# Expert tiles of one expert and 256 rows beside pair tiles, in straight code

### What is the reference?

```python
def _L0_gnn_ref(feature, graph, weight, wq, wk):
    output = jnp.einsum('bni,io->bno', feature, weight)
    q = jnp.einsum('bni,io->bno', feature, wq)
    k = jnp.einsum('bni,io->bno', feature, wk)
    alpha = jnp.einsum('bno,bmo->bnm', q, k)
    alpha = jnp.maximum(alpha, 0.0) * (graph != 0).astype(alpha.dtype)
    alpha = jax.nn.softmax(alpha, axis=1)
    return jnp.einsum('bnm,bmo->bno', alpha, output)

def _L0_ffn_ref(x, Wg, W1, W2):
    ...
    logits = xf @ Wg
    topk_scores, topk_idx = jax.lax.top_k(logits, TOP_K)
    probs = jax.nn.softmax(topk_scores, axis=-1)
    combine = combine.at[jnp.arange(T)[:, None], topk_idx].add(probs)
    h = jax.nn.relu(jnp.einsum('td,edc->etc', xf, W1))
    y = jnp.einsum('etc,ecd->etd', h, W2)
    out = jnp.einsum('te,etd->td', combine, y)

x = x + _L0_gnn_ref(_layernorm(x, axis=-1), adj, ...)
x = x + _L0_ffn_ref(_layernorm(x, axis=-1), Wg, W1, W2)
```

### What was edited?

A tile now has either one expert for all of its 256 rows (25 a phase, tables FT and FY) or two units of 128 rows with an expert number each (10 pair tiles a phase, tables UT and UY): 35 tiles a phase. The first array holds each token by the lower of its two expert numbers and the second by the higher, and the gates are put in that order. One-expert tiles are loaded with one DMA, and their hidden products have 256 columns. All tiles are written out in straight code, and TensorE loads the expert numbers of the next tile between the two halves of the output products.

```diff
-    TILES = ((T + E * (P - 1)) // P + SUB - 1) // SUB
+    FULL = (T - (E - 1) * (ROWS - 1)) // ROWS
+    HALVES = -(-((T + (E - 1) * (P - 1)) // P - SUB * FULL) // SUB)
+    HU = SUB * HALVES
+    TILES = FULL + HALVES
     NT = 2 * TILES
...
+    HALVED = [EARLY + 3 + 2 * h + h // 2 for h in range(HALVES)]
...
+                if halved(n):
+                    for s in range(SUB):
+                        row = sp.value_load(UT[0:1, 1, f + s:f + s + 1], min_val=0, max_val=E * REGION - P)
+                        sp.dma_start(XF[:, q, s, :], sorted_x[c][bass.ds(row, P), :]).then_inc(tile_loaded[q], 16)
+                else:
+                    row = sp.value_load(FT[0:1, 1, f:f + 1], min_val=0, max_val=E * REGION - ROWS)
+                    src = sorted_x[c][bass.ds(row, ROWS), :].rearrange("(s p) n -> p s n", s=SUB)
+                    sp.dma_start(XF[:, q], src).then_inc(tile_loaded[q], 16)
...
+                dve.tensor_tensor(pair[:, :, 0:1], one, two, ALU.min).then_inc(index_float, 1)
+                dve.tensor_tensor(pair[:, :, 1:2], one, two, ALU.max).then_inc(index_float, 1)
+                for a, than in enumerate((ALU.is_le, ALU.is_gt, ALU.is_le)):
+                    dve.tensor_tensor(order[:, :, a:a + 1], one, two, than).then_inc(order_ready, 1)
...
+                for c in range(2):
+                    dve.tensor_tensor(gated[:, c, :, :], order[:, :, c:c + 2],
+                                      gates[:, :, c:c + 1].broadcast_to([P, JT, 2]), ALU.mult).then_inc(gate_steps, 1)
+                dve.wait_ge(gate_steps, n_g + 5)
+                dve.tensor_tensor(X2S[:, par, :, D + 1:D + 3], gated[:, 0, :, :], gated[:, 1, :, :],
+                                  ALU.add).then_inc(gate_steps, 1)
...
-            def steps(i, last=False):
-                es = [experts(EARLY + RING * i - 1)]
-                for q in range(RING):
-                    n = EARLY + RING * i + q
-                    es.append(experts(n))
-                    if not (last and q == RING - 1):
-                        used = i + EARLY // RING + (1 if q == RING - 1 else 0)
-                        rows_t(n + 1, (q + 1) % RING, 16 * SUB * (used + 1))
-                    hidden(n, q % 2, es[q + 1])
-                    expert_out(n - 1, 1 - q % 2, es[q])
-                return es[RING]
...
+            def experts(n):
+                f = entry(n)
+                if halved(n):
+                    return [pe.value_load(UT[0:1, 0, f + s:f + s + 1], min_val=0, max_val=E - 1) for s in range(SUB)]
+                return [pe.value_load(FT[0:1, 0, f:f + 1], min_val=0, max_val=E - 1)]
...
-            with pe.Fori(0, LATE) as i:
-                steps(i)
-            pe.wait_ge(factor_steps, N_TY[1])
-            with pe.Fori(LATE, LATE + SECOND - 1) as i:
-                steps(i)
-            expert_out(NT - 1, 1, steps(LATE + SECOND - 1, last=True))
+            for n in range(4, NT):
+                if n < NT - 1:
+                    rows_t(n + 1)
+                hidden(n, e)
+                out_half(n - 1, 0, before_e)
+                if n + 1 in (EARLY, TILES):
+                    pe.wait_ge(table_steps, N_FULL[(n + 1) // TILES])
+                if (n + 1) % TILES == HALVED[0]:
+                    pe.wait_ge(table_steps, N_HALF[(n + 1) // TILES])
+                after = experts(n + 1) if n < NT - 1 else None
+                out_half(n - 1, 1, before_e)
+                before_e, e = e, after
+            expert_out(NT - 1, before_e)
```

More of the change, by code:

```diff
@@ L70, in build_program, with halved, entry, loaded @@
     WIDE = D + META
-    TILES = ((T + E * (P - 1)) // P + SUB - 1) // SUB
+    FULL = (T - (E - 1) * (ROWS - 1)) // ROWS
+    HALVES = -(-((T + (E - 1) * (P - 1)) // P - SUB * FULL) // SUB)
+    HU = SUB * HALVES
+    TILES = FULL + HALVES
     NT = 2 * TILES
-    UNITS = SUB * TILES
-    EU = SUB * EARLY
     assert JT == 4 and KT == 4 and CT == 2 and E == 8 and B % 2 == 0
[L76 to L81, removed]
+    assert (T - 2 * N - (E - 1) * (ROWS - 1)) // ROWS >= EARLY == 2 * RING
+    HALVED = [EARLY + 3 + 2 * h + h // 2 for h in range(HALVES)]
+    assert HALVED[-1] < TILES - 1 and HALVES % 2 == 0 and HU % 5 == 0
+    def halved(n):
+        return n % TILES in HALVED
+    def entry(n):
+        c, t = divmod(n, TILES)
+        before = sum(h < t for h in HALVED)
+        return c * HU + SUB * before if halved(n) else c * FULL + t - before
+    def loaded(n):
+        return sum(16 * SUB if halved(m) else 16 for m in range(n % RING, n + 1, RING))
+    ENTRIES = max(FULL, HU)
     sorted_x = [nc.dram_tensor(f"sorted_x{c}", [E * REGION, WIDE], F32).ap() for c in range(2)]
@@ L142, in build_program @@
         tixf = sb("tixf", [P, JT, 2], F32)
+        pair = sb("pair", [P, JT, 2], F32)
+        order = sb("order", [P, JT, 3], F32)
+        gates = sb("gates", [P, JT, 2], F32)
+        gated = sb("gated", [P, 2, JT, 2], F32)
         OH = sb("OH", [P, JT, GROUPS], F16)
@@ L164, in build_program @@
         tmpee = sb("tmpee", [P, GROUPS, GROUPS], F32)
[L165 to L169, removed]
+        entry_iota = sb("entry_iota", [P, ENTRIES], F32)
+        tex, tst, trow, valid = [sb(f"entry{a}", [P, ENTRIES], F32) for a in range(4)]
+        first_rows = sb("first_rows", [P, 3, 2], F32)
+        FT = sb("FT", [P, 2, 2 * FULL], I32)
+        FY = sb("FY", [P, 2 * FULL], F32)
+        UT = sb("UT", [P, 2, 2 * HU], I32)
+        UY = sb("UY", [P, 2 * HU], F32)
         padrow = sb("padrow", [P, GROUPS], I32)
@@ L323, in build_program @@
         YB = [[ACC[2], ACC[3]], [MT, RB]]
[L325 to L328, removed]
+        past, pastn = [WM[:, :, :, :].rearrange("p a k n -> p (a k n)").bitcast(F32)[
+            :, a * ENTRIES * GROUPS:(a + 1) * ENTRIES * GROUPS] for a in range(2)]
         pads = [ADJ[:, 0:3 * WIDE].bitcast(F32).rearrange("p (e n) -> p e n", e=3),
@@ L337, in build_program @@
         N_EARLY = 15
[L338 to L341, removed]
+        N_COUNTS = N_EARLY + 10
+        N_F0 = N_COUNTS + 13
+        N_H0 = N_F0 + 25
+        N_F1 = N_H0 + 13
+        N_H1 = N_F1 + 25
+        N_FULL = [N_F0, N_F1]
+        N_HALF = [N_H0, N_H1]
+        N_EARLY_FY = 7
+        N_FACTORS = N_EARLY_FY + 10
         block = ctx.enter_context(nc.Block())
@@ L456, in _ @@
             for c in range(2):
[L457 to L462, removed]
-                    for q in range(RING):
[L464 to L471, removed]
+                for n in range(max(EARLY, c * TILES), (c + 1) * TILES):
+                    if n in (EARLY, TILES):
+                        sp.wait_ge(table_steps, N_FULL[c])
+                        settle(sp)
+                    if n == c * TILES + HALVED[0]:
+                        sp.wait_ge(table_steps, N_HALF[c])
+                        sp.wait_ge(pads_scattered[c], E * 16)
+                        settle(sp)
+                    load_tile(n)
         @block.gpsimd
@@ L601, in _ @@
             scatter(B - 1, 1)
-            for n in range(1, EARLY):
+            for n in range(1, NT):
+                if n == TILES:
+                    for q in range(RING):
+                        pool.wait_ge(y_added[q], 16 * SUB * len(range(q, TILES, RING)))
                 add_rows(n, n % RING)
[L604 to L612, removed]
-            for q in range(RING):
[L615 to L627, removed]
+                if n == EARLY // 2:
+                    pool.wait_ge(table_steps, N_COUNTS)
+                    pool.wait_ge(pad_tokens, 3)
+                if n == TILES + EARLY // 2:
+                    pool.wait_ge(pad_tokens, 6)
+                c, t = divmod(n, TILES)
+                if EARLY // 2 <= t < EARLY:
+                    for e in range(2 * t - EARLY, 2 * t - EARLY + 2):
+                        pad(c, e)
+            for q in range(RING):
+                pool.wait_ge(y_added[q], 16 * SUB * len(range(q, NT, RING)))
         @block.scalar
@@ L778, in _ @@
             result(2, 2, 0)
[L780 to L784, removed]
-            def steps(i, last=False):
[L787 to L792, removed]
-                steps(i)
-            steps(NT // RING - 3, last=True)
-            result(NT - 1, RING - 1, 1)
+            for n in range(4, NT):
+                if n < NT - 1:
+                    rows_high(n + 1, 1 - n % 2)
+                hidden(n, n % 2)
+                result(n - 1, (n - 1) % RING, 1 - n % 2)
+            result(NT - 1, (NT - 1) % RING, (NT - 1) % 2)
         @block.vector
@@ L827, in route @@
                 dve.tensor_copy(tixf[:, :, :], tix[:, :, 0:2]).then_inc(index_float, 1)
-                dve.wait_ge(index_float, r + 1)
+                dve.wait_ge(index_float, 3 * r + 1)
+                one, two = tixf[:, :, 0:1], tixf[:, :, 1:2]
+                dve.tensor_tensor(pair[:, :, 0:1], one, two, ALU.min).then_inc(index_float, 1)
+                dve.tensor_tensor(pair[:, :, 1:2], one, two, ALU.max).then_inc(index_float, 1)
```

(145 more changed lines are left out.)

204 lines of the change are left out of this document (81 added, 123 removed).

### Where does the old version spend its time?

The page is one execution under the profiler, slowest core; times in us unless marked ns, Lnnn a source line. Parts: engine busy times, 40 slices in busy tenths (PEclk is TensorE's granted clock), DMA queues, the critical chain, the costliest instruction groups (busy, mean ns, idle before and its releaser), DMA issues.

```text
span 1394.4 us, 29369 instructions
## 1 busy us (share of the span) xinstructions
PE 1294.9 (93%) x9152; PEld 757.1 (54%) x9153; DVE 803.6 (58%) x2088; ACT 515.8 (37%) x910; POOL 503.8 (36%) x540
## 2 busy tenths in 40 slices
PE   6979999999999999999999988899998999989995
PEld 3435444544554455445444466666666666666663
DVE  5647667766776777677667758743333333333331
ACT  3425434543454345435533332232333223322331
POOL 1010442244224413441343167543343345344343
PEclk9999999999999999999999999999999999999998
DMA  7202543354335334532433168767676677767665
GB/s 241 62 32 90 183 168 107 93 184 147 106 113 182 126 106 134 179 126 85 158 142 104 45 216 172 171 134 142 123 144 131 135 141 189 141 132 138 135 126 73
DMA packets 121717, 186.61 MB, mean 134 GB/s; under 512 B 43328, under 2 KB 47424, under 8 KB 121664
## 3 DMA queue, kind: packets, MB, share of 16 engines
q1 hardware_dynamic: 89408, 109.22, 25.9%
q0 software_dynamic: 32256, 76.70, 25.8%
HBM read 84.03 MB, written 93.45 MB: 127 GB/s over the span
## 4 chain that ended last, share of the span: by engine, by line
PE 66%; DVE 15%; issue 8%; ACT 6%; POOL 3%; DMA 0%; DVEq 0%; POOLq 0%
PE ACC L1335 52%; PE TX L1412 5%; ACT PR L711 3%; PE MT L1335 3%; PE RB L1335 3%; DVE bs L806 3%; DVE RL L1149 2%; PE TX L1363 2%; DVE PR L1163 2%; DVE X2T L882 1%; POOL rs L517 1%; ACT EX L708 1%; ACT XN L646 1%; DVE srs L1159 1%; DVE sbias L1152 1%
## 5 line engine op out<-in xcount | busy, mean ns | idle before, releaser
L1335 PE MATMUL ACC<-XN,W1H 128*128 128x128 f16 x2304 | 256.4, 228 | 1.0 <-DVE XN L941 0.6
L1335 PE MATMUL ACC<-XN,W1L 128*128 128x128 f16 x1152 | 237.0, 225 | 0.0
L549 POOL DMA_INDIRECT sorted_x<-X2S,slot x128 | 125.1, 977 | 243.0 <-DVE X2S L865 194.6
L1335 PEld LDWEIGHTS ACC<-XN,W1H 128*128 x2304 | 164.7, 101 | 34.3 <-issue 1.9
L1335 PE MATMUL ACC<-VV,PR 128*128 128x512 f16 x768 | 176.3, 380 | 0.7 <-DVE VV L1189 0.4
L591 POOL DMA_INDIRECT out_dram<-XTL,token x72 | 113.9, 1582 | 171.3 <-DVE XTL L1253 151.3
L591 POOL DMA_INDIRECT out_dram<-XTH,token x72 | 114.6, 1591 | 131.1 <-DVE XTH L1253 111.8
L1335 PE MATMUL ACC<-XTH,WM 128*128 128x512 f16 x512 | 156.2, 382 | 3.9 <-DVE WM L935 3.9
L1335 PE MATMUL ACC<-WV,XTH 128*128 128x512 f16 x512 | 152.3, 379 | 0.0
L1335 PE MATMUL ACC<-TT,XTH 128*128 128x512 f16 x512 | 152.3, 379 | 0.0
L1221 DVE SCALAR_TENSOR_TENSOR RL<-ACC,RL 128x512 f16<-128x512 f32 x72 | 49.7, 690 | 165.6 <-ACT RL L752 165.6
(11 more groups left out here) (220 smaller groups left out, 2182.3 us busy)
## 6 DMA issues: line engine op xcount, KB each, us to landing
XBUF<-sorted_x SPq DMA_DIRECT2D x144, 264.0 KB, 3.6
XBUF<-in_x_dram SPq DMA_DIRECT2D x16, 1024.0 KB, 5.4
ADJ<-in_adj_dram SPq DMA_DIRECT2D x16, 1024.0 KB, 5.1
out_dram<-XBUF SPq DMA_DIRECT2D x16, 1024.0 KB, 4.4
wraw<-in_L_ffn_W_dram SPq DMA_DIRECT2D x16, 512.0 KB, 6.1
sorted_x<-X2S,slot POOLq DMA_INDIRECT x128
out_dram<-XTH,token POOLq DMA_INDIRECT x72, 5.9
out_dram<-XTL,token POOLq DMA_INDIRECT x72
```

The costliest lines, as they stand in the source:

```text
L549: pool.indirect_dma_start(out=sorted_x[c], out_offset=bass.IndirectOffsetOnAxis(ap=slot[:, par, j, c:c + 1], axis=0), in_=X2S[:, par, j, : ...
L1335: last = pe.matmul(bank, left(a, k), right(c, k), start=(k == 0 and n == 0), stop=(k == whole - 1 and n == 2))
```

### How fast was the old version?

| | before |
|---|---|
| time, median of 3 runs | 1395.83 us (1394.42 to 1397.67) |
| the profiled execution's own time | 1396.17 us |
| its span | 1394.4 us |
| TensorE matmul busy | 1294.9 us (93%) |
| TensorE weight load busy | 757.1 us (54%) |
| VectorE busy | 803.6 us (58%) |
| ScalarE busy | 515.8 us (37%) |
| GpSimd busy | 503.8 us (36%) |

### Did it help?

Faster: a run takes 6.3% less time than it did.

The changed kernel takes 1306.77 us, the median of 4 runs (1306.08 to 1307.83), against 1395.12 us for the kernel before in the same comparison. The ratio is 0.9366, with a 95% interval of 0.9349 to 0.9383: faster by 88.4 us. The profiled execution has a span of 1305.3 us. The matmuls in the profile fell from 9152 to 7816, since the 50 one-expert tiles have 24 hidden products in place of 48 and two tiles of 68 matmuls each are gone.

What follows compares the result with a forecast made beforehand. The prediction took TensorE, busy 91 of 100 us, to bound the expert part. Savings of 57, 8 and 15 us made 80 us, with 2 to 5 us perhaps lost to contention: 1318 us, range 1288 to 1352 us.

Steps and rivals of the forecast that it cites:

- TensorE limits the expert part: Behind the sixteen batches, the last 600 us or so: TensorE is the limit, busy 91 of 100 us, DMA engines 69%.
- products of 256 columns in place of 128 bring a tile 0.7 us: Hidden products of a one-expert tile: 24 of 256 columns shrink 3.42 us to about 2.7 us.
- a one-expert tile 1.15 us: Expert part: 50 one-expert tiles save about 1.15 us each, 57 us in all.
- 0.45 us a tile: TensorE's gaps: straight code, with numbers loaded between the two output halves, takes back some 0.45 us a tile.
- a pair tile 0.4 us: Expert part: 20 pair tiles save 0.4 us each, 8 us in all.
- the gaps down to loop ends and to the place where the expert numbers are loaded: Waits before transposes, 39.4 us, up to 2.5 us at once, read as loop ends and loads of expert numbers.
- two tiles fewer at 15 us: Expert part: two tiles fall away, saving 15 us.
- 2 to 5 us for contention: DMA work, 5.3 us a tile, stays under a tile of 6.5 us; some contention may take 2 to 5 us back.
- the eight extra VectorE operations a batch: In the batches: eight small operations, under 1.3 us, vanish in an idle gap of 1.84 us before the last residual.
- Its strongest rival: Straight code fetched over loaded DMA engines stalls TensorE, adding 88 us, about 1404 us; slower by over 0.2%: 0.05.

### Why was the prediction right in its time and wrong in its steps?

The main cause of the measured outcome is the stream of TensorE's instructions. In the kernel before, a tile of 256 rows had weight addresses to work out for each of two experts, and two expert numbers to load; the array ran ahead of this stream and had to wait for it, which shows as 0.08 us a product in the later hidden products and as gaps of up to 2.5 us before transposes. In its trace the address instructions (40 a tile) take 4.9 us of a tile's 7.89 us and the number loads 2.2 us. One expert a tile leaves 20 address instructions and one load, and the array sets the pace: 6.08 us a tile. With all else as in the changed kernel and its hidden products cut to 128 columns, a second load of the same expert number with its own addresses cost 62.0 us (1370.4 against 1308.4 us).

The forecast was 1318 us with a range of 1288 to 1352 us, and 1306.8 us was measured. Its steps:

- It said that TensorE limits the expert part. That is right, but it took the engine's busy share of 91% for the array's work. More than half of what was won in a tile (1.0 of 1.8 us) was in hidden products whose instructions came late, inside what the profile counts as busy.
- It said that products of 256 columns in place of 128 bring a tile 0.7 us, because instructions arrive late. The effect that it named, late instructions, is the true one, and the size was near for the tile that it read (3.42 to 2.62 us, 0.80 us) and too small for the mean (3.60 to 2.62 us, 0.98 us). But it gave the gain to the width. With the changed kernel's products cut back to 128 columns the kernel took 1308.4 us, no measurable difference, and 48 such products took 2.68 us. The kernel before, given the wide products of one expert and nothing else, took 1306.8 us; that edit also took its address instructions from 40 to 24 a tile, with 2.5 number loads as before. Either relief is enough, and the second adds nothing.
- It gave a one-expert tile 1.15 us. That term was mis-sized: a steady tile went from 7.89 us in the mean (the forecast had counted 7.69) to 6.08 us, 1.8 us. Of the missing part 0.3 us is the hidden products' and the rest gaps: the forecast took 0.45 us a tile back for them, and all of them went, about 0.8 us (7.89 less 6.08 less 0.98 for the hidden products).
- It gave a pair tile 0.4 us. That was mis-sized most: 17 pair tiles of the steady stretches took 6.1 to 6.8 us, 6.5 us in the mean, so 1.4 us less than a tile before, though each still has two numbers and 48 products. That the one-expert tiles between them let the instructions run ahead is the likely reason; no run puts two pair tiles side by side.
- It put the gaps down to loop ends and to the place where the expert numbers are loaded. With TensorE's loops written out alone, the kernel before gained 25.5 us (1372.0 us), so the loops are part of it. The number loads are part of it by what they cost the stream (2.2 us a tile), but their place is not: with the numbers loaded ahead of the transposes again, the changed kernel took 1301.2 us, a little less than 1306.8 us.
- It reckoned two tiles fewer at 15 us. No run isolates this. What fits with it: the changed kernel with two numbers a tile, with straight code on all engines, two tiles fewer and the waits for the pads, took 1370.4 us, and the kernel before with only TensorE's loops written out 1372.0 us. Two tiles (15 us) and steady tiles of 7.29 in place of 7.50 us (some 14 us over 68 tiles) less the 27.7 us of the waits leave an estimate of about 1 us, near the measured 1.6 us.
- It allowed 2 to 5 us for contention. Here it missed a step altogether: loads of pair tiles wait for the pad rows, and with the first pair tile at position 11 of a phase in place of a first such wait at tile 28, TensorE stood 11.3 us in either phase. With the first pair tile at position 15 the stops vanished and the kernel took 1279.0 us, 27.7 us less. This loss and the undersized gain per tile had opposite signs. That the sum came out near is luck: without the overlooked wait the time of 1279.0 us lies below the forecast's whole range.
- It took the eight extra VectorE operations a batch to vanish in a gap. The trace agrees, to about 2 us for all 16 batches together: the first transposes of the expert part start at 798.04 us, against 795.88 us before.
- Its strongest rival, straight code fetched too slowly, did not occur: straight code has steady tiles of 6.08 us, with the DMA engines at 0.85 of their time.

The Trainium skill, on its page "TensorE: Matmul & The Clock Gate", section "Back-to-back issue gap", gives about 81 ns a product for a sustained stream of weight loads and 128-column products, and about 56 ns only for one in isolation. This case shows both figures in sustained streams with a weight load for each product: 0.08 us in the kernel before, where the stream carries two experts' numbers and addresses, and 0.056 us over 48 products in a row where it carries one (2.68 us). Here 81 ns is therefore no bound of the array: 0.08 us is the pace at which the addresses come (0.237 us for three products), and the measurement decides. The page "Advanced Engine Details and Errata" of the Trainium skill, section "Engine Queue Depths", gives TensorE a queue of 64 instructions. No run here measures that depth; the trace agrees in kind, since with TensorE's loops written out alone the hidden products of a tile start at 0.056 us each for 24 products and fall to 0.08 us behind them, as when a stored lead runs out.

Of the two parts of the stream the address arithmetic weighs more. The wide products in the kernel before kept both loads and still gained 90.3 us, and the trace of the kernel before has 4.9 us of address instructions in a tile against 2.2 us for the number loads. What stays open is what a number load costs by itself: no run takes one out and leaves the addresses.

### What carries over to other kernels?

A TensorE that is busy nine tenths of the time need not be at its pace: compare the distance of equal products' starts within one tile. Where it grows (0.056 to 0.08 us here) and gaps are put down to issue, count what else is in the stream, such as register loads and addresses that depend on them (the trace lists them, 40 and 2.5 a tile here), and take out of it until products run at their own length; once they do, further relief of the same kind is worth nothing. And where a reordering moves the first use of something ahead, look for the wait that came with the old place: here it gave back 28 us of about 116 us, and moving the pair tiles four places later got them back.

### What did the runs show that I had not expected?

- A second load of an expert number in TensorE's program, with a second set of addresses, costs about 1.1 us a tile (7.29 us in the mean in place of 6.15 us), although the array's work is the same.
- The kernel before with wide products of one expert in each looped tile reaches the time of the whole change, 1306.8 us, with loops on every engine and two number loads a tile.
- A stop of 11.35 us of TensorE costs more than itself: its granted clock was 0.53 of full speed in the ten us in which it started again, the tile behind it took 8.8 us in place of 6.1 us, and both stops together cost 27.7 us, against 22.6 us of waiting.
